# Two layers of masked graph attention: order of the bank sums and of the row and result transfers in layer 2

## The diff under test

For passes 2 to 7 `vector_high1` is split in two steps: the first half stands between the AND and the XOR of unit 1, the second behind the XOR; ScalarE's bank copies stand among the signs of unit 2 instead of unit 1. Pass 1 keeps its order. The divide and the final add of the result move from 2.5 to 3.5 and from 4 to 5. SyncE requests the f1 row of pass p+1 behind the edges of unit 6 of pass p (which wait for masks of pass p-1), and behind it stores a result; before, it stored results at the end of a round of edges, waiting for the final add of the pass that has just ended, and requested the row after that.

```diff
--- before.py
+++ after.py
@@ -33,7 +33,7 @@
 SPREAD = 16.0
 LOGIT = 30.0
 
-STEPS_AT = ((1, 1.5, 2, 2.5, 3, 4, 4.5, 5, 5.5, 6.5, 7, 7), (0, 0.5, 1, 1.5, 2.5, 4))
+STEPS_AT = ((1, 1.5, 2, 2.5, 3, 4, 4.5, 5, 5.5, 6.5, 7, 7), (0, 0, 0.5, 1, 1.5, 2.5, 4), (0.5, 1, 1.5, 2, 2.5, 3.5, 5))
 ALL = (1, 2, 3, 4, 5, 6, 7)
 SIGNS_OF = {0: (1, 2, 3, 5, 6, 7), **{p: ALL for p in range(1, 2 * NW)}}
 LAG = 2
@@ -46,8 +46,8 @@
 ONE8 = 32.0
 CODE = 96.0
 BIT = (0x40404040, 0x20202020)
-SUMS_AT = (2, 1)
-SIGN_LEAD = (1, 2)
+SUMS_AT = (2, 1, 2)
+SIGN_LEAD = (1, 2, 1)
 ROWS_BANK = 7
 VMAX = 31.0
 WARM = 8
@@ -303,8 +303,9 @@
                     last.then_inc(L1["s_ready"], 1)
 
         def scalar_unit1(act, p, g):
-            if g == SUMS_AT[1] and p > 0:
-                lead = SIGN_LEAD[1]
+            form = 1 if p == 1 else 2
+            if g == SUMS_AT[form] and p > 0:
+                lead = SIGN_LEAD[form]
                 scalar_signs1(act, p, g, 0, lead)
                 scalar_low1(act, p - 1, 0)
                 scalar_signs1(act, p, g, lead, lead + 1)
@@ -510,14 +511,21 @@
 
             nc.vector.tensor_scalar(factor1, uv[:, bass.ds(b * KW, KW), 1, hh], 1.0, None, ALU.mult).then_inc(L1["uv_ready"], 1)
 
-        def vector_high1(dve, p, b, hh):
-
-            for half in range(2):
-                c = slice(520 * half, 520 * half + 520)
-                dve.wait_ge(L1["b_scaled"], 2 * p + half + 1)
-                nc.vector.tensor_tensor(flat["acc"][:, c].rearrange("p (b m w) -> p b m w", b=4, m=2), halves1(half)[0],
-                                        flat["low"][:, c].rearrange("p (b m w) -> p b m w", b=4, m=2),
-                                        ALU.add).then_inc(L1["banks_free"], 4)
+        def vector_high1(dve, p, half):
+
+            c = slice(520 * half, 520 * half + 520)
+            dve.wait_ge(L1["b_scaled"], 2 * p + half + 1)
+            nc.vector.tensor_tensor(flat["acc"][:, c].rearrange("p (b m w) -> p b m w", b=4, m=2), halves1(half)[0],
+                                    flat["low"][:, c].rearrange("p (b m w) -> p b m w", b=4, m=2),
+                                    ALU.add).then_inc(L1["banks_free"], 4)
+
+        def vector_high1a(dve, p, b, hh):
+
+            vector_high1(dve, p, 0)
+
+        def vector_high1b(dve, p, b, hh):
+
+            vector_high1(dve, p, 1)
 
         def vector_join1(dve, p, b, hh):
             dve.wait_ge(L1["banks_free"], KW * p + KW)
@@ -1032,26 +1040,33 @@
                     sp.wait_ge(L1["t_ready"], taken_by(p - 1))
                 row_load(sp, p)
 
+            def result_of(p):
+
+                sp.wait_ge(L1["x_done"], p + 1)
+                if p == NW - 1:
+                    sp.dma_start(out_t[:, T - KW:T, 0:64], x[:, T - KW:T, 0:64]).then_inc(out_done, 16)
+                elif p == 2 * NW - 1:
+                    sp.dma_start(out_t[:, T - KW:T, 64:D], x[:, T - KW:T, 64:D]).then_inc(out_done, 16)
+                else:
+                    b = block_of(p)
+                    sp.dma_start(out_t[:, b * KW:b * KW + KW, :], x[:, b * KW:b * KW + KW, :]).then_inc(out_done, 16)
+
             def factored1():
                 sp.wait_ge(v_mm, NB)
                 rows_of(1)
                 for g in range(RAW, NG):
                     load_edges(sp, 0, g)
                 for p in range(1, 2 * NW):
-                    if p >= 2:
-                        rows_of(p)
                     for g in range(NG):
                         sp.wait_ge(L1["mask_ready"], NG * (p - 1) + g + 1)
                         load_edges(sp, p, g)
-                    b = p - NW - 1
-                    if b >= 0:
-                        sp.wait_ge(L1["x_done"], p)
-                        sp.dma_start(out_t[:, b * KW:b * KW + KW, :], x[:, b * KW:b * KW + KW, :]).then_inc(out_done, 16)
-                    if p == NW:
-                        sp.wait_ge(L1["x_done"], p)
-                        sp.dma_start(out_t[:, T - KW:T, 0:64], x[:, T - KW:T, 0:64]).then_inc(out_done, 16)
-                sp.wait_ge(L1["x_done"], 2 * NW)
-                sp.dma_start(out_t[:, T - KW:T, 64:D], x[:, T - KW:T, 64:D]).then_inc(out_done, 16)
+                        if g == NG - 2:
+                            if p + 1 < 2 * NW:
+                                rows_of(p + 1)
+                            if p > NW:
+                                result_of(p - 2)
+                result_of(2 * NW - 2)
+                result_of(2 * NW - 1)
                 sp.wait_ge(out_done, 16 * (NW + 1))
 
             def general1():
@@ -1360,11 +1375,11 @@
 
                     vector_unit1(dve, 0, g, signs_of_next)
 
-            results1 = (vector_high1, vector_join1, vector_sum1, vector_rden1, vector_divide1, vector_add1)
+            results1 = (vector_high1a, vector_high1b, vector_join1, vector_sum1, vector_rden1, vector_divide1, vector_add1)
 
             def pass1(p):
 
-                at, earlier = STEPS_AT[1], (block_of(p - 1), head_of(p - 1))
+                at, earlier = STEPS_AT[1 if p == 1 else 2], (block_of(p - 1), head_of(p - 1))
                 vector_factors1(dve, p - 1, *earlier)
                 dve.wait_ge(f1_in[p % 2], 16 * (p // 2) + 16)
                 for g in range(NG):
```

## What the kernel has to compute

```python
def _L1_gnn_ref(h, adj, W1, b1, W2, b2, W3, b3, a):      # layer 2; 4096 nodes, 128 features, 2 heads
    W1h = (h @ W1.T + b1).reshape(n, HEADS, C)
    W2h = (h @ W2.T + b2).reshape(n, HEADS, C)
    W3h = (h @ W3.T + b3).reshape(n, HEADS, C)
    s1 = jnp.einsum('nhc,hc->nh', W1h, a1)
    s2 = jnp.einsum('nhc,hc->nh', W2h, a2)
    e = jax.nn.leaky_relu(s1[:, None, :] + s2[None, :, :], ALPHA)
    e = jnp.where(adj[:, :, None] == 1, e, NEG)
    att = jax.nn.softmax(e, axis=1)
    return jnp.einsum('ijh,jhc->ihc', att, W3h).reshape(n, HEADS * C)

h = jnp.maximum(_layernorm(x, axis=-1), 0.0)
x = x + _L0_gnn_ref(h, L0_gnn_inlayer2, adj, ...)        # layer 1: the same form, one head
h = jnp.maximum(_layernorm(x, axis=-1), 0.0)
x = x + _L1_gnn_ref(h, adj, ...)
```

## Where the time went without the edit

| what | value |
|---|---|
| time, median of 3 runs | 569.03 us (567.98 to 569.87) |
| profiled execution: its own time, and its span | 567.58 us, 565.8 us |
| busy share PE, DVE, ACT over the span | 92%, 88%, 77% |
| ends of passes 0 to 7, as ScalarE's second bank copy in the chain of waits | 335.69, 367.66, 399.92, 432.19, 464.12, 495.49, 526.85, 558.22 us |
| stretch 401 to 432 us: PE, DVE, ACT busy | 29.43, 29.55, 27.78 us |
| stretch 494 to 525 us: PE, DVE, ACT busy | 30.16, 26.74, 26.98 us |
| one ACT sign, 128x1024 (L300) | 1136 ns |
| one DVE AND, XOR, sign (L407, L411, L396) | 1219, 1220, 742 ns |
| one DVE bank add, one ACT bank copy (L518, L506) | 700, 603 ns |

### Profiler output for the unedited kernel

How to read it: one execution, slowest core, us unless ns; L and a number is a source line. 1 busy time by engine, 2 the same in 40 slices (tenths; PEclk the granted TensorE clock), 3 DMA queues, 4 the chain that set the end, 5 groups by cost and what they waited for, 6 DMA issues and landing times. The chain is left out here.

```text
span 565.8 us, 16160 instructions
## 1 busy us (share of the span) xinstructions
PE 521.7 (92%) x6482; PEld 478.5 (85%) x6482; DVE 495.2 (88%) x903; ACT 435.4 (77%) x617; POOL 22.8 (4%) x28
## 2 busy tenths in 40 slices
PE   5779999999999999999855999999899999999994
PEld 4557888888888888888745998989899999999994
DVE  3899999999999999998569989899898969797893
ACT  0879995868686777773469999798898979797960
POOL 1300001010101010101000000000000000000000
PEclk9899999999999999999986999999999999999999
DMA  8998499999999999994217454625452280918310
GB/s 274 315 376 259 141 369 379 374 361 356 381 354 390 346 386 329 406 343 175 99 39 242 135 186 121 196 97 163 138 150 78 52 305 6 328 43 256 119 39 21
DMA packets 73423, 129.09 MB, mean 228 GB/s; under 512 B 6616, under 2 KB 14488, under 8 KB 73368
## 3 DMA queue, kind: packets, MB, share of 16 engines
q1 hardware_dynamic: 68632, 125.95, 64.0%
q10 hardware_dynamic: 4736, 2.36, 1.6%
HBM read 109.38 MB, written 18.91 MB: 227 GB/s over the span
## 5 line engine op out<-in xcount | busy, mean ns | idle before, releaser
L430 PE MATMUL banks<-xy,mask 128*128 128x130 f16 x4096 | 246.7, 220 | 8.1 <-DVE mask L411 8.0
L430 PEld LDWEIGHTS banks<-xy,mask 128*128 128x128 fp8e4 x4096 | 243.0, 98 | 10.1 <-DVE mask L411 8.4
L459 PE MATMUL banks<-xy,mask 128*128 128x258 f16 x2048 | 230.0, 273 | 5.3 <-DVE mask L367 2.4
L459 PEld LDWEIGHTS banks<-xy,mask 128*128 128x128 fp8e4 x2048 | 198.7, 97 | 35.9 <-issue 6.4
L300 ACT ACTIVATE sign<-edge,nfc 128x1024 int8<-128x1024 f32 x201 | 212.0, 1136 | 9.5 <-DMA edge<-f_rows 9.4
L267 ACT ACTIVATE sign<-f1bc,nfc 128x512 int8 (+1 forms) x256 | 160.6, 719 | 0.8 <-issue 0.8
L349 DVE TENSOR_SCALAR edge<-raw 128x2048 uint8<-128x2048 int32 x64 | 77.9, 1220 | 0.2 <-issue 0.2
L488 ACT ACTIVATE tb<-banks,uvcur 128x258 f32<-128x258 f32 x32 | 15.1, 473 | 57.8 <-PE banks L459 57.8
L407 DVE SCALAR_TENSOR_TENSOR mask<-f1bc,sign 128x1024 int32<-128x1024 int32 x32 | 39.0, 1219 | 9.3 <-ACT sign L300 9.3
L359 DVE SCALAR_TENSOR_TENSOR mask<-edge,sign 128x512 int32<-128x512 int32 x64 | 43.6, 681 | 2.3 <-ACT sign L267 1.3
L367 DVE SCALAR_TENSOR_TENSOR mask<-edge,mask 128x512 int32<-128x512 int32 x64 | 43.8, 684 | 0.1
(11 more groups left out here) (140 smaller groups left out, 280.8 us busy)
## 6 DMA issues: line engine op xcount, KB each, us to landing
raw<-in_adjT SPq DMA_DIRECT2D x64, 1024.0 KB, 7.9
codes<-edge SPq DMA_DIRECT2D x64, 256.0 KB, 7.8
f1bc<-codes SPq DMA_DIRECT2D x32, 512.0 KB, 5.3
featT<-codes SPq DMA_DIRECT2D x32, 512.0 KB, 5.0
edge<-f_rows SPq DMA_DIRECT2D x8, 512.0 KB, 5.2
x<-in_x ACTq DMA_DIRECT2D x4, 512.0 KB, 12.0
featT<-in_inlayer2T SPq DMA_DIRECT2D x4, 512.0 KB, 7.9
result<-x SPq DMA_DIRECT2D x3, 512.0 KB, 3.7
```

What stands on the lines that cost most here:

```text
L430: mm = nc.tensor.matmul(bank[k][:, 130 * kind:130 * kind + 130], mask1(g, kind)[:, c], v[:, G * g + j, hh, kind, :, :], start=False, stop= ...
L459: mm = nc.tensor.matmul(sums(L, k, 0)[kind], mask_of(L, g, kind, 0)[:, c], v[:, t, 0, kind, :, :], start=begin, stop=end)
```

## On the chip

Change in run time: -1.3%.

| | before | changed |
|---|---|---|
| time, median | 569.22 us (567.98 to 569.87, 4 runs) | 561.55 us (560.88 to 562.88, 4 runs) |
| ratio, 95% interval | | 0.987 (0.985 to 0.9891) |
| profiled execution: time, span | 567.58, 565.8 us | 561.06, 559.3 us |
| end of pass 0 to end of pass 7 of layer 2 | 222.53 us | 215.47 us |
| TensorE waits for masks behind the end of pass 0 (before: the waits of the earlier trace rows) | 8.0 us, 10 times | 1.3 us, once |

The change is 7.67 us faster by the medians. The two traces put 7.06 us of it into layer 2; what comes ahead of the end of pass 0 took 0.53 us longer in this profile, and moved by 2.5 us over the profiles of this study (335.69 to 338.21 us), with the same code there.

What follows compares the result with a forecast made beforehand. The prediction took layer 2 to be bound by TensorE. Savings of 1.5 us (passes 5 to 7) and 3.3 us (passes 2 to 4) summed to 4.8, taken as 4.5, giving 564.5 us, range 562.4 to 567.4.

Steps and rivals of the forecast that it cites:

- layer 2 stops only at pass boundaries: Layer 2: matmuls run back to back except at pass boundaries; TensorE waits 8.0 us for masks in ten places.
- the AND fits into idle time of VectorE: Unit 1 at pass boundaries: its AND (1.22 us) can run ahead of the first add, in time VectorE spends idle.
- The sum, 4.8 us: Layer 2 boundaries of passes 2 to 7: savings of 1.5 + 3.3 = 4.8 us, taken as 4.5.
- the late term: Boundaries of passes 5 to 7: 0.5 us saved at each, 1.5 us in the sum.
- The stall of 0.35 us: Pass boundaries after the change: TensorE wants bank 4 before the second add ends, so about 0.35 us of stall stays.
- the early term: Boundaries of passes 2 to 4: about 1.1 us saved at each, 3.3 us in the sum.
- the earlier row: Earlier f1 row request: removes 9.4 us of waits that hold nothing up themselves, and pays for ScalarE's later evacuation.
- The way to a slower kernel that I named: Six boundaries: ScalarE's first evacuation 1.5 us late, 0.3 to 1 us lost at each, about 572 us; slower given 0.05.
- ScalarE's move of its copies: Pass boundaries: ScalarE evacuates two signs (2.1 us) later, against idle time of 2.96 us early, 0.64 ahead of pass 6.

## Review

### Why the forecast had the direction right and the gain too small

The main cause: in layer 2 of the kernel before, VectorE did its two adds of the emptied banks back to back behind unit 0, and waited 1.1 us between them for ScalarE's second copy, before it could touch the masks of unit 1. The join, 0.6 us more, stood between the AND and the XOR. TensorE reached unit 1 before its mask was ready and stood still, at each boundary of passes and, in passes 2 to 4, again ahead of unit 2, unit 3 or both. The change puts the AND of unit 1 ahead of the first add and the XOR between the adds, so the mask is ready in time. With VectorE's order alone put back (the adds and the result steps behind them), and all else of the change kept, the kernel took 568.85 us and its passes 1 to 7 took 222.54 us, as before (222.53); with the change they took 215.47 us. The transfers add nothing: changed alone they left the passes at 222.53 us, and with them and the final add put back the passes took 215.49 us. ScalarE's later copies gain nothing by themselves either (they are in the kernel of 222.54 us), but the new order needs them, as the last point below shows.

Point by point:

- **That layer 2 stops only at pass boundaries, where the mask of unit 1 is late because the adds stand ahead of it: right.** The waits of TensorE for masks fell from 8.0 to 1.3 us, and what is left belongs to pass 1, which kept its order. In one respect this was too narrow: in passes 2, 3 and 4 TensorE also stopped ahead of later units.
- **That the AND fits into idle time of VectorE: right.** Neither its place ahead of the first add nor the XOR's ahead of the second is needed: with the first add in its old place and the AND between the adds the passes took 214.99 us, and with the AND ahead of both adds and the XOR behind them 215.43 us. In both kernels the join stood behind the XOR, and the sum, reciprocal and divide later too, so the AND by itself isn't shown to give the whole gain. An estimate from the rows: TensorE's weight loads want the mask 3.98 us after the end of a pass (500.49 - 1.02 - 495.49). With the AND between the adds the XOR ended 3.20 us after it at the boundary of passes 6 and 7; with the join back in its place, 0.61 us more, that is 3.81 us, just in time. At the boundary of passes 2 and 3 it ended 3.74 us after it, and with the join back some 0.4 us of stall would be left. No run put the join back alone.
- **The sum, 4.8 us, taken as 4.5, with a range down to 562.4 us: wrong by size**, and this is the step that failed. 7.06 us came, and the measured 561.55 us lies 0.85 us under the range. Two terms of the sum were too small, and 4.8 was lowered to 4.5 without a reason. For passes 5 to 7 I had 1.5 us, and it is 31.37 + 31.36 + 31.37 - 30.52 - 30.79 - 30.51 = 2.28 us. For passes 2 to 4 I had 3.3 us, and it is 32.26 + 32.27 + 31.93 - 30.64 - 30.52 - 30.51 = 4.79 us.
- **Why the late term was too small.** I took 0.84 us for the stall, the idle time on the row of the matmuls. The row of the weight loads says 1.02 us. These are the loads behind three of the stalls in the kernel before (timeline, PEld; the idle time in brackets):

```profile
405.53 7.47 PEld L430 LDWEIGHTS banks<-xy,mask 128*128 128x128 fp8e4 x128 [1.63 <-DVE mask L411]
413.29 11.79 PEld L430 LDWEIGHTS banks<-xy,mask 128*128 128x128 fp8e4 x202 [0.29 <-DVE mask L411]
...
500.49 26.15 PEld L430 LDWEIGHTS banks<-xy,mask 128*128 128x128 fp8e4 x448 [1.02 <-DVE mask L411]
```

  A matmul's record is 0.22 us long, but in a running stream a matmul follows the last after 0.06 us; the record of the last one ahead of a stall covers the first 0.17 us of the standstill. So each stall costs about 0.17 us more than the matmul row shows. (The profile models the ends of matmuls, so the 0.22 us are not a measured length; the lengths of the passes are the proof.) A pass at full pace takes 30.36 us; 30.36 + 1.02 is 31.38, and 31.37 was measured. The Trainium skill (Perfetto Trace Analysis, Identifying the Most-Contended Engine) advises to judge how close TensorE is to its limit by the use made of its FLOP rate and the busy share of its weight loads and not by the busy share of the matmuls, as pipelined instructions look smaller in a trace. Here too the weight loads were the row to go by, 1.02 against 0.84 us, but the matmuls made TensorE look busier and not less busy: 30.16 us against 29.98 us of weight loads from 494 to 525 us. The Trainium skill (TensorE: Matmul & The Clock Gate, Single matmul latency) gives (398 + N) / 2.4 ns for a single bf16 matmul at full clock, which makes 220 ns for N = 130 as an estimate; the trace has 220 ns as the mean for the f16 and fp8 matmuls here, with ends that are modelled.
- **The stall of 0.35 us that I said would stay, since banks 4 to 7 come free a little late: right in kind, half in size.** It is 0.17 to 0.23 us at each of the six boundaries, for the second add, 1.14 us in all where I had left 2.1. With both adds ahead of the XOR it was gone, and passes 5 and 7 ran at 30.36 and 30.35 us. Pass 6 has one more gap of 0.21 us at its start, in the changed kernel as in that one (30.55 us there), for which the trace names no releaser.
- **Why the early term was too small.** I counted one stall of 1.46 us at each early boundary, less the 0.35 us that would stay. The first stalls were 0.85, 1.46 and 0.93 us by the matmul rows, so 1.46 was the largest of them; and there were further stalls behind the first, when TensorE had caught up with VectorE: 1.02, 0.49 and 0.41 us at one boundary, 1.63 and 0.29 at the next, 1.08 and 0.48 at the third, by the weight loads, 5.40 us in all. By luck the two errors nearly cancelled: three times 1.46 is 4.4 us, and the matmul rows show 4.2 us for all seven stalls. What was missing in the end is the same as in the late term, the 0.17 us that each matmul row hides, and the smaller stall that stayed. The further gaps went with the first ones; that VectorE was ahead from there on is my reading of it. After the change 0.23 + 0.17 + 0.17 = 0.57 us stayed; 5.40 - 0.57 = 4.83, against 4.79 measured. Over passes 2 to 7 I had 6.9 us of stalls less 2.1 that stay, 4.8; the weight loads show 8.46 less 1.35, 7.11, and the lengths of the passes fell by 7.07.
- **That the earlier row holds nothing up by itself: right** (568.28 us with the transfers alone, and 568.66 us for the kernel before, taken beside it). **That it is needed to pay for ScalarE's later copies: wrong.** With the old row request and the new order, ScalarE still stood 0.61, 0.59 and 0.20 us early at its first copy ahead of passes 5, 6 and 7. The row is released by VectorE's final add, and with the new order that add comes 1.8 us earlier against the copy: the change on VectorE paid for itself, though with only 0.20 us to spare at the last boundary. The way to a slower kernel that I named, ScalarE 1.5 us late, did not come about for that reason.
- **ScalarE's move of its copies, which I counted only as a risk, is what the new order rests on.** With the copies alone put back among the signs of unit 1 the kernel took 581.79 us, 13 us more than before: the AND needed a sign that stood behind a copy in ScalarE's order, and the first add stood behind the AND, so TensorE waited 1.94 us for its banks at each of six boundaries. Whether the copies could stay in their old place if the first add did too was not tried, and is open.

### What to carry to other kernels

Where an engine has to do two short jobs that each wait for a different event, take out from behind the second all that the next stage can have done earlier, and use the idle time ahead of and between them for it. Here that was one instruction of 1.2 us, which could stand in a gap of 1.1 us, and one of 0.7 us that nobody waited for and that went behind the mask; together with the result steps behind it they gave all of the 7 us. Before you order work so, follow each input of the moved instruction back through the other engine's order: a sign written behind a copy turned the same move into a loss of 13 us, five times 1.55 us of it with a lower clock. For the price of a stall of TensorE compare the lengths of a whole period with and without it, or read the weight loads: the row of the matmuls hid 0.17 us of each here, and the stalls in the following units went with the first.

### What the hardware showed that I had not expected

Stalls of 1.94 us, with TensorE busy all the time on either side, were followed by a lower clock. With the bank copies put back, five of six such stalls were followed, about one microsecond after the matmuls had begun again, by a stretch at the lower level (1.2 GHz, where the granted clock is 0.5 of 2.4 GHz: 0.54 from 405.40 to 408.90 us and 0.50 from 439.4 to 442.4), in which eight matmuls took 1.07 us instead of 0.63; that cost 1.55 us on top of 2.11 us of standstill. After the first of the six, just as long, the clock stayed at 1.00 (371.6 to 380 us); what made it different is open. The stalls of up to 1.46 us in the kernel before were followed by a granted clock of 1.00 (405.5 to 412 us, 500.5 to 506 us). So the price of a wait of TensorE wasn't in proportion to its length: here a stall of 1.46 us by the matmuls cost 1.63 us, and one of 1.94 us cost 3.66 us in five cases of six.
